# Moving adapter index arithmetic and weight remainders between VectorE and GpSimd in the opening of a two-block LoRA kernel

**Profiler page.** How to read it: one execution, slowest core, us unless ns; L and a number is a source line. 1 busy time by engine, 2 the same in 40 slices (tenths; PEclk the granted TensorE clock), 3 DMA queues, 4 the chain that set the end, 5 groups by cost and what they waited for, 6 DMA issues and landing times.

```text
span 104.8 us, 2166 instructions
## 1 busy us (share of the span) xinstructions
PE 93.5 (89%) x733; PEld 78.2 (75%) x733; DVE 68.0 (65%) x220; ACT 43.7 (42%) x88; POOL 39.0 (37%) x42
## 2 busy tenths in 40 slices
PE   5999995009999999999999999999999999999970
PEld 2597882008799788988898888888988888898860
DVE  1269989994421997498604983988029839891890
ACT  3472604405693069802970489009803840000300
POOL 4002986996920000699900004998000072000000
PEclk9999999965599999999999999999999999999997
DMA  2999807426993693222569200222600002314046
GB/s 36 356 348 291 362 19 181 131 62 113 422 276 95 126 356 72 59 55 58 145 154 324 104 0 0 100 100 47 260 0 0 3 0 69 137 52 149 6 168 232
DMA packets 14989, 14.33 MB, mean 137 GB/s; under 512 B 10114, under 2 KB 11394, under 8 KB 14594
## 3 DMA queue, kind: packets, MB, share of 16 engines
q1 hardware_dynamic: 14050, 11.82, 35.1%
q0 software_dynamic: 640, 2.10, 7.2%
q10 hardware_dynamic: 288, 0.28, 1.1%
HBM read 9.99 MB, written 4.19 MB: 135 GB/s over the span
## 4 chain that ended last, share of the span: by engine, by line
PE 87%; issue 7%; DVE 3%; DVEq 0%
PE main L631 15%; PE main L637 14%; PE main L643 14%; PE aw_ps L673 12%; PE side L725 5%; PE main L658 3%; PE main L657 3%; PE main L659 3%; PE aw_ps L749 3%; PE main L772 3%; PE side L673 2%; DVE xs L520 2%; PE side L705 2%; PE main L749 1%; PE side L749 1%
## 5 line engine op out<-in xcount | busy, mean ns | idle before, releaser
L309 POOL TENSOR_TENSOR x_lo<-xs,x_hi 128x512 fp32r<-128x512 f32 x12 | 15.0, 1284 | 25.7 <-ACT x_hi L329 25.7
L631 PE MATMUL main<-x_hi,w_hi 128*128 128x512 f32 (+1 forms) x64 | 18.6, 414 | 0.0
L637 PE MATMUL main<-x_hi,w_lo 128*128 128x512 f32 (+1 forms) x64 | 17.7, 400 | 0.0
L643 PE MATMUL main<-x_lo,w_hi 128*128 128x512 f32 (+1 forms) x64 | 17.0, 387 | 0.0
L637 PEld LDWEIGHTS main<-x_hi,w_lo 128*128 128x128 f32 x64 | 12.4, 197 | 2.8
L673 PE MATMUL aw_ps<-aws,xs 128*128 128x136 f32 x112 | 14.1, 279 | 0.0
L643 PEld LDWEIGHTS main<-x_lo,w_hi 128*128 128x128 f32 x64 | 12.1, 192 | 2.6
L673 PEld LDWEIGHTS aw_ps<-aws,xs 128*128 128x128 f32 x112 | 13.7, 190 | 0.2
L631 PEld LDWEIGHTS main<-x_hi,w_hi 128*128 128x128 f32 x64 | 11.8, 197 | 2.5 <-DVE w_hi L543 0.2
L361 ACT ACTIVATE a_ops<-a_hi 64x512 fp32r<-64x512 f32 x12 | 7.6, 630 | 10.7 <-POOL a_rest L293 10.6
L479 DVE TENSOR_TENSOR xs<-main,xs 128x512 f32<-128x512 f32 x15 | 9.9, 683 | 2.8 <-PE main L659 2.8
(11 more groups left out here) (111 smaller groups left out, 145.8 us busy)
## 6 DMA issues: line engine op xcount, KB each, us to landing
out_t<-xs SPq DMA_DIRECT2D x16, 256.0 KB, 2.3
xs<-x_t SPq DMA_DIRECT2D x3, 1024.0 KB, 6.4
b1s<-b_t SPq DMA_DIRECT2D x64, 32.0 KB, 2.0
xs<-x_t SPq DMA_DIRECT2D x4, 256.0 KB, 4.2
ws<-w_t SPq DMA_DIRECT2D x4, 256.0 KB, 5.6
b0s<-b_t SPq DMA_DIRECT2D x1, 256.0 KB, 5.6
aws<-aw_t ACTq DMA_DIRECT2D x1, 204.0 KB, 4.0
rows<-a_t,row_at POOLq DMA_INDIRECT x8, 4.0
```

What stands on the lines that cost most here:

```text
L309: nc.gpsimd.tensor_tensor(x_lo[:, t % 2, c], xs[:, t, c], x_hi[:, t % 2, c].bitcast(F32), ALU.subtract).then_inc(x_lo_ready, 1)
L631: nc.tensor.matmul(out_ap, w_hi[:, c, k], x_hi[:, s, k, n], start=(k == 0), stop=False)
L637: nc.tensor.matmul(out_ap, w_lo[:, c, k], x_hi[:, s, k, n], start=False, stop=False)
L643: last = nc.tensor.matmul(out_ap, w_hi[:, c, k], x_lo[:, s, k, n], start=False, stop=False)
```

**Starting point.**

| | us |
|---|---|
| time, median of 3 runs (lowest, highest) | 107.45 (106.88, 107.86) |
| the profiled execution: span | 104.8 |
| TensorE (PE) busy in the span | 93.5 |
| VectorE (DVE), ScalarE (ACT), GpSimd (POOL) busy | 68.0, 43.7, 39.0 |
| last routing products of the first tile: start, duration | 7.91, 0.63 |
| VectorE: first and last index operation, start | 9.31, 13.84 |
| VectorE: first read of the first tile's logits | 16.25 |
| fourth weight block: first product, start; first expert product, start | 24.38, 29.05 |
| third weight block: first product, start; last four, start and duration | 14.17; 15.98, 1.07 |

**Computes.**

```python
# block 0: dense product + gated mixture of 8 rank-16 LoRA experts, top 2 of 8
base   = einsum('btd,od->bto', x, W)
logits = einsum('btd,ed->bte', x, Wr) + one_hot(language_id, E) * 5.0   # [:, None, :]
topw, topi = top_k(logits, 2)
gates  = sum(one_hot(topi, E) * softmax(topw)[..., None], axis=-2)
h      = einsum('btd,erd->bter', x, A0)
x      = x + base + 2.0 * einsum('bter,bte,eor->bto', h, gates, B0)
# block 1: one rank-16 adapter of 64 for each sequence
Bx     = einsum('bni,bri->bnr', x, B1[adapter_id])
x      = x + einsum('bnr,bor->bno', Bx, A1[adapter_id])
```

**Modification.** The two forms of the adapter indices come in one array (8 + 64 columns, the list broadcast to all partitions) in one transfer. It and the language ids are now loaded ahead of the second weight block. GpSimd does the index arithmetic where it made the weight remainders, and VectorE makes those, between the steps of the first tile's routing. The fills of `down_ops`, `rank_no` and `own_in_half` go to VectorE's start. The language bias is no tile of its own: one instruction scales and adds it. ScalarE does the first exponential before it rounds `b0`.

```diff
 # sync
             sp.dma_start(ws[:, 0], w[:, 0]).then_inc(w_loaded[0], 16)
+            sp.dma_start(language_ids[:], language_id.rearrange("p (t j) -> p t j", t=NB)).then_inc(language_loaded, 16)
+            sp.dma_start(adapter_ids[:], adapter).then_inc(adapter_loaded, 16)
             sp.dma_start(ws[:, 1], w[:, 1]).then_inc(w_loaded[1], 16)
-            sp.dma_start(adapter_ids[:], adapter_id).then_inc(adapter_loaded, 16)
-            sp.dma_start(adapter_row[:], adapter_list).then_inc(adapter_loaded, 16)
-            sp.dma_start(language_ids[:], language_id.rearrange("p (t j) -> p t j", t=NB)).then_inc(language_loaded, 16)
...
-            sp.wait_ge(row_clamped_ready, 1)
+            sp.wait_ge(clamped_ready, 1)
 # gpsimd
-            for c in range(1, K):
-                pool.wait_ge(w_hi_ready, c)
-                nc.gpsimd.tensor_tensor(w_lo[:, c], ws[:, c], w_hi[:, c].bitcast(F32),
-                                        ALU.subtract).then_inc(w_lo_ready, 1)
+            pool.wait_ge(adapter_loaded, 16)
+            nc.gpsimd.tensor_scalar(wrap[:], adapter_ids[:], 0.0, float(adapters), ALU.is_lt,
+                                    ALU.mult).then_inc(index_step, 1)
+            pool.wait_ge(index_step, 1)
+            nc.gpsimd.tensor_tensor(wrapped[:], wrap[:], adapter_ids[:], ALU.add).then_inc(index_step, 1)
+            pool.wait_ge(index_step, 2)
+            nc.gpsimd.tensor_scalar(clamped[:], wrapped[:], 0.0, float(adapters - 1), ALU.max,
+                                    ALU.min).then_inc(clamped_ready, 1)
+            pool.wait_ge(clamped_ready, 1)
+            nc.gpsimd.tensor_scalar(row_base[:], clamped[:, 0:NG], float(rank), None, ALU.mult).then_inc(index_step, 1)
+            pool.wait_ge(index_step, 3)
+            pool.wait_ge(rank_ready, 1)
+            nc.gpsimd.tensor_tensor(row_at[:], row_base[:], rank_no[:].broadcast_to([P, NG]),
+                                    ALU.add).then_inc(row_at_ready, 1)
             pool.wait_ge(row_at_ready, 1)
 # scalar
+            exp_gap(0)
             act.wait_ge(b0_loaded, 16)
             round_hi(b0_hi[:], b0s[:], b0_hi_ready)
-            exp_gap(0)
 # vector
-                    last = nc.vector.tensor_tensor(logits[:, j], h[:, :, H:AWN], bias[:, u, j], ALU.add)
+                    last = nc.vector.scalar_tensor_tensor(logits[:, j], is_language[:, u, j], LANG_BIAS,
+                                                          h[:, :, H:AWN], ALU.mult, ALU.add)
...
+            def w_rest(c):
+                dve.wait_ge(w_hi_ready, c)
+                split_lo(w_lo[:, c], ws[:, c], w_hi[:, c], w_lo_ready)
...
+            for h in range(2):
+                nc.vector.memset(down_ops[halves[1 - h], :, h, GT // 2:].bitcast(F32), 0.0).then_inc(pads_ready, 1)
+            dve.wait_ge(const_ready, 1)
+            nc.vector.tensor_scalar(rank_no[:], part_no[:], rank - 1, None, ALU.bitwise_and).then_inc(rank_ready, 1)
+            dve.wait_ge(const_ready, 4)
+            nc.vector.tensor_tensor(own_in_half[:], own_batch[:, 0:BPG // 2], own_batch[:, BPG // 2:],
+                                    ALU.add).then_inc(vector_step, 1)
-            then_wait(nc.vector.tensor_scalar(rank_no[:], part_no[:], rank - 1, None, ALU.bitwise_and))
...
-            nc.vector.tensor_scalar(row_clamped[:], row_wrapped[:], 0.0, float(adapters - 1), ALU.max,
-                                    ALU.min).then_inc(row_clamped_ready, 1)
...
-            then_wait(nc.vector.tensor_scalar(bias[:], is_language[:], LANG_BIAS, None, ALU.mult))
-            for h in range(2):
-                nc.vector.memset(down_ops[halves[1 - h], :, h, GT // 2:].bitcast(F32), 0.0).then_inc(pads_ready, 1)
+            w_rest(1)
+            top_two(0)
+            pick()
+            w_rest(2)
+            gate_h(0)
+            w_rest(3)
             dve.wait_ge(b0_hi_ready, 1)
             split_lo(b0_lo[:], b0s[:], b0_hi[:], b0_lo_ready)
-            top_two(0)
-            pick()
-            gate_h(0)
             gt_rest(0)
-            dve.wait_ge(const_ready, 4)
-            then_wait(nc.vector.tensor_tensor(own_in_half[:], own_batch[:, 0:BPG // 2], own_batch[:, BPG // 2:],
-                                              ALU.add))
```

More of the change, by code:

```diff
@@ L51, with two_block_kernel @@
 WARM = 6
-def two_block_kernel(nc, x, adapter_id, adapter_list, language_id, w, aw, b0, a1, b1, out, *, tokens_per_batch,
+def two_block_kernel(nc, x, adapter, language_id, w, aw, b0, a1, b1, out, *, tokens_per_batch,
                      experts, rank, adapters):
@@ L128, in two_block_kernel @@
         rank_no = sb("rank_no", [P, 1], I32)
[L129 to L136, removed]
+        IDS = NG + NG * BPG
+        adapter_ids = sb("adapter_ids", [P, IDS], I32)
+        wrap = sb("wrap", [P, IDS], I32)
+        wrapped = sb("wrapped", [P, IDS], I32)
+        clamped = sb("clamped", [P, IDS], I32)
+        row_base = sb("row_base", [P, NG], I32)
         row_at = sb("row_at", [P, NG], I32)
@@ L139, in two_block_kernel @@
         is_language = sb("is_language", [P, NB, TILES, experts])
-        bias = sb("bias", [P, NB, TILES, experts])
         main = [psum(f"main{i}") for i in range(4)]
@@ L172, in two_block_kernel @@
         gap_ready, gated_ready = sem("gap_ready"), sem("gated_ready")
-        x2_ready, row_at_ready, row_clamped_ready = sem("x2_ready"), sem("row_at_ready"), sem("row_clamped_ready")
-        vector_step = sem("vector_step")
+        x2_ready, row_at_ready, clamped_ready = sem("x2_ready"), sem("row_at_ready"), sem("clamped_ready")
+        vector_step, index_step = sem("vector_step"), sem("index_step")
+        rank_ready = sem("rank_ready")
         aw_done, base_done, lora_done = sem("aw_done"), sem("base_done"), sem("lora_done")
@@ L225, in load_b1 @@
                 _, ids = nc.values_load_multi_w_load_instructions(
-                    row_clamped[0:1, g * BPG:(g + 1) * BPG], engines=[mybir.EngineType.SP], min_val=0,
-                    max_val=adapters - 1, skip_runtime_bounds_check_because="VectorE clamped them")
+                    clamped[0:1, NG + g * BPG:NG + (g + 1) * BPG], engines=[mybir.EngineType.SP], min_val=0,
+                    max_val=adapters - 1, skip_runtime_bounds_check_because="GpSimd clamped them")
                 for b, adapter in enumerate(ids):
@@ L535, in add_x2 @@
                     one(i, 1).then_inc(x2_ready, 1)
+            def w_rest(c):
+                dve.wait_ge(w_hi_ready, c)
+                split_lo(w_lo[:, c], ws[:, c], w_hi[:, c], w_lo_ready)
             nc.vector.memset(zeros[:], 0.0).then_inc(zeros_ready, 1)
+            for h in range(2):
[5 more added lines that the diff above has]
+                                    ALU.add).then_inc(vector_step, 1)
+            steps[0] += 1
             for c in range(K):
@@ L545, in _ @@
             split_lo(w_lo[:, 0], ws[:, 0], w_hi[:, 0], w0_lo_ready)
-            dve.wait_ge(const_ready, 2)
-            dve.wait_ge(adapter_loaded, 32)
-            then_wait(nc.vector.tensor_scalar(rank_no[:], part_no[:], rank - 1, None, ALU.bitwise_and))
[L551 to L557, removed]
-            nc.vector.tensor_scalar(row_clamped[:], row_wrapped[:], 0.0, float(adapters - 1), ALU.max,
-                                    ALU.min).then_inc(row_clamped_ready, 1)
             dve.wait_ge(language_loaded, 16)
@@ L835 @@
         "x_t": x.reshape(NB, TB, K, P).transpose(3, 0, 2, 1),
-        "adapter_id": np.repeat(adapter.reshape(-1, P // R).T, R, axis=0),
-        "adapter_list": adapter.reshape(1, B),
+        "adapter": np.concatenate([np.repeat(adapter.reshape(-1, P // R).T, R, axis=0),
+                                   np.broadcast_to(adapter.reshape(1, B), (P, B))], axis=1),
         "language_id": np.repeat(language.reshape(-1, P // T).T, T, axis=0),
```

**Forecast.** TensorE was taken to bound the kernel. Shorter idle time (5.2 to 6.6 us) and the clock (1.9 us) were to save 7.1 to 8.5 us, likeliest 7.4, giving 100.0 us, range 98.4 to 103.0.

**Outcome.** Change in run time: -6.8%.

The changed kernel takes 99.64 us (median of 4 runs, 99.39 to 99.72) beside 107.47 us for the kernel before (106.88 to 107.86). The ratio is 0.9322, 95% interval 0.9264 to 0.9379. 100.0 us was predicted, in a range of 98.4 to 103.0. Ratios and their intervals compare the means of the fast runs, those within 1.5% of a kernel's fastest (this leaves out one of four runs of experiment e1 and two of e5, and 0.9322 counts every run of the kernel before on record), so they are not exactly the quotients of the medians. The profiled execution has a span of 97.4 us instead of 104.8, and TensorE is busy for 95% of it instead of 89%.

What follows compares the result with a forecast made beforehand.

Steps and rivals of the forecast that it cites:

- take the index arithmetic off VectorE, about 4.8 us: Opening, 9.3 to 14.0 us: VectorE loses this work, gains three remainders of about 0.7 us; logits near 11.3 us.
- the gate may collide again, idle time 0 to 1.4 us: First tile's gate: GpSimd's second-tile remainder, from near 14 us, may slow it; TensorE's idle time shrinks, 5.2 to 6.6 us saved.
- the clock gives back 1.9 us: Fourth weight block: after so short a pause TensorE's clock stays up, saving 1.9 us of 4.7 us.
- later stages have TensorE busy throughout, so the gain should stay: After the opening: loads and packing also move forward, so the gain of 7.1 to 8.5 us stays, likeliest 7.4.
- The way to a slower kernel: Second and third weight blocks: late remainders stall TensorE, its clock falls, gates no earlier: 109 us; slower by over 1%: 0.05.

Runs made afterwards that it cites:

- e1: The kernel before, with GpSimd's four first gathers put ahead of its remainders of the second tile, which wait for the first tile's gated output: 102.23 us, ratio 0.9558.
- e5: The changed kernel with index arithmetic back on VectorE and weight remainders back on GpSimd, the new order kept: 102.57 us, ratio 0.9536.

**Why the prediction was right.**

**What made the kernel faster.** In the kernel before, TensorE stood idle for 6.56 us, waiting for the first tile's gates, and then ran mostly at the lower of its two clock levels, 1.2 instead of 2.4 GHz (0.56 granted on average from 23.6 to 29 us). In the changed kernel the gates are ready while the third weight block still runs: the pause is 0, the clock is 1.00, and the time falls from 107.47 to 99.64 us (ratio 0.9322, 0.9264 to 0.9379). The main cause is that the gates are ready 7.78 us earlier (first gated output from 15.29 instead of 23.07 us). Two things make that up: VectorE reads the first tile's logits 4.57 us earlier (11.68 instead of 16.25), and its gate arithmetic, which so comes ahead of GpSimd's tensor operations instead of beside them, takes 1.17 us instead of 5.0; the steps between, which now hold a weight remainder, take 0.62 us more. The end of the collision was tried alone, and by itself it is worth the larger part: with nothing changed in the old kernel but GpSimd's order, so that its remainder of the second tile came behind the gates, the gate arithmetic took about 1.2 us and the ratio was already 0.9558 (0.9472 to 0.9645), 4.4 of the 6.8%. The earlier logits were not tried without the end of the collision.

The Trainium skill states the rule in SBUF — State Buffer, section "Who interferes with whom": VectorE in its two-port modes, or with two SBUF inputs, and a GpSimd instruction that reads SBUF exclude each other, and whoever comes first holds the port for its whole instruction. The traces agree in kind: beside GpSimd the addition of one to 128x4 elements took 1.28 us instead of 0.16, while an operation with one of its inputs in PSUM, as the second half of the gated output in the changed kernel, took 0.48 us beside GpSimd as without it. GpSimd's gathers held no gate operation up: beside them these took 0.15 to 0.23 us.

**The step "take the index arithmetic off VectorE, about 4.8 us".** The size was read rightly from the old trace but put down to the wrong thing. It was long because GpSimd made the weight remainders beside it: three of its eight operations took 1.19 to 1.30 us, the others 0.15 to 0.18. In the timeline of the kernel before:

```profile
9.77 3.96 POOL L297 TENSOR_TENSOR w_lo<-ws,w_hi 128x512 fp32r<-128x512 f32 x3 [7.59 <-ACT w_hi L329]
9.90 1.19 DVE L553 TENSOR_SCALAR clamped<-wrapped 128x8 int32<-128x8 int32 x1
...
11.12 1.30 DVE L554 SCALAR_TENSOR_TENSOR row_at<-clamped,rank_no 128x8 int32<-128x8 int32 x1
...
12.56 1.25 DVE L557 CUSTOM_DVE_ANT_0 row_wrapped<-row_wrap,adapter_row 1x128 uint16<-1x128 uint16 x1
```

In the changed kernel with that arithmetic back on VectorE, merged into four operations, it took 0.9 us and the ratio was 0.9263 (0.9193 to 0.9334), no worse than with it on GpSimd. With the weight remainders put back on GpSimd as well, the ratio rose to 0.9536 (0.9441 to 0.9631), so it is this half of the exchange that counts for the time. It does not count for the gates: even then the logits were read at 11.60 us and the gates were ready in time, because the four operations were over when GpSimd's first remainder began, and because the fills, the bias and the remainder of `b0` (2 us together in the kernel before) no longer stood ahead of the routing. Merging and order brought the routing forward, not the change of engines; merging and order were not tried apart. In the one trace of that kernel the collision hit the remainder of `b0`, 6.01 us long, and TensorE waited 3.13 us behind it; that execution took 102.74 us, and whether those of 100.92 and 102.41 us, from which the ratio comes, had the same wait is not shown.

**The step "the gate may collide again, idle time 0 to 1.4 us".** It came out at the good end, 0. GpSimd's remainder of the second tile was forecast to start near 14 us; it started at 15.49, and the gate was through by 15.29. GpSimd was busy with its gathers until 15.02 and then waited 0.47 us for ScalarE's rounding, which had itself waited 1.23 us for the second tile to land. The margin of 0.2 us is thin, and part of it is given by a load and not by the order of the program; in another execution of the same kernel it was 1.2 us (14.42 to 15.63), with GpSimd waiting 1.74 us for the rounding. So the good end is in part luck.

**The step "the clock gives back 1.9 us".** Right. With the pause of the old kernel filled by products of zeros, the gates as late as ever, the clock stayed at 1.00, the fourth weight block took 2.82 us instead of 4.67, and the ratio was 0.9846 (0.9784 to 0.9909), about 1.6 us. In the Trainium skill, TensorE: Matmul & The Clock Gate, Part 1, the slow clock is the resting state and activity releases it. The traces agree: behind the unfilled pause of 6.56 us the granted clock was 0.56 on average over 5.4 us, behind the filled one it was 1.00.

**The step "later stages have TensorE busy throughout, so the gain should stay".** This term was mis-sized by about 1 us. The idle time of 6.56 us and the clock (2.25 us from the first transposes to the first expert product, which took 5.44 us before and 3.19 after) come to 8.8 us, more than the likeliest 7.4 that was forecast; the gain in span was 7.4. In one execution of the changed kernel the first weight block began 1.4 us late, because a slice of x landed late; the third block then ended 1.25 us later than before, which left 7.56 us at the first expert product. In another execution the first block began at 8.84 us and TensorE was 1.17 us further on at the first expert product. Yet they reached the second tile's transposes at 32.20 and 32.00 us (39.77 in the kernel before). In the second of them a new wait sets the pace there, and TensorE stands idle for 0.54 us: the second tile's exponential stands behind eight copies on ScalarE, which wait for GpSimd's remainders. So the forecast of 100.0 us was near for two reasons that offset each other, and that much is luck: it allowed for a collision that didn't come, and it did not see this wait. That the order of the small loads delays the start was tried and fell: starts of 8.75 and 8.84 us were seen with them ahead, 9.07 with them behind.

**The way to a slower kernel** (weight remainders late on VectorE, TensorE stalled in its second and third blocks) didn't come about. In the changed kernel the remainders for these two blocks ended at 11.76 and 14.20 us, before the blocks' products with them, and TensorE had no idle time within these blocks.

**What to carry to other kernels.**

When small operations of VectorE take over a microsecond in one stage and 0.2 us in another, look at what GpSimd does in the same microseconds before moving work: changing GpSimd's order alone gave 4.4% here, and moving the index arithmetic between the two engines nothing that could be measured. A collision that is moved can hit the next operation of the same kind (twice here, for 6.70 and 6.01 us), so follow the chain to the first use on TensorE. And after a pause is removed, look for the second-latest input of the next stage; here it took back about 1 us.

**What the runs showed of the hardware that was not expected.**

A VectorE operation that meets a series of GpSimd instructions may wait for one of them or for the whole series. Beside four remainders of about 1.25 us each (4.92 to 5.01 us together), the gate operations of the old kernel waited one instruction at a time (0.97 to 1.28 us each), while with other alignments one operation waited out everything that GpSimd had in a row: a scale of 128x4 elements 5.07 us, the remainder of `b0` 6.01 us, a sum of 128x4 elements 6.70 us (with two further remainders in the row). The section of the Trainium skill named above (SBUF — State Buffer, "Who interferes with whom") speaks of the one instruction that holds the port; these three waits are longer. By the recorded starts the scale and the remainder of `b0` even began 0.10 and 0.46 us before GpSimd's first instruction of the series, and still waited it out; the traces do not show when the port was granted. What decides between the two was not tried.
